# Eighteen chunks instead of sixteen, expert outputs scaled after the second product, and a split time-step projection

**Profiler page.** How to read it: one execution, slowest core, us unless ns; L and a number is a source line. 1 busy time by engine, 2 the same in 40 slices (tenths; PEclk the granted TensorE clock), 3 DMA queues, 4 the chain that set the end, 5 groups by cost and what they waited for, 6 DMA issues and landing times. The chain is left out here.

```text
span 768.4 us, 12485 instructions
## 1 busy us (share of the span) xinstructions
PE 718.1 (93%) x4267; PEld 431.2 (56%) x4267; DVE 542.0 (71%) x948; ACT 466.5 (61%) x574; POOL 257.8 (34%) x167
## 2 busy tenths in 40 slices
PE   6988999999999999999999999989899999989897
PEld 5765756464656555555646565554555555445463
DVE  3334748877786878777776877784888867787573
ACT  1045476767677575757666675666567676766442
POOL 1115424242434444433341434340534434242200
PEclk8899999999999999999999999999899999999999
DMA  4200026061432515160605234160350725060733
GB/s 99 65 14 1 27 54 190 0 197 59 133 123 78 178 54 200 38 215 13 239 33 171 80 96 147 36 194 27 95 162 20 218 84 163 17 226 2 227 127 116
DMA packets 60031, 81.04 MB, mean 105 GB/s; under 512 B 5530, under 2 KB 59726, under 8 KB 59982
## 3 DMA queue, kind: packets, MB, share of 16 engines
q1 hardware_dynamic: 59534, 79.88, 33.7%
q10 hardware_dynamic: 448, 0.53, 0.3%
HBM read 68.33 MB, written 4.33 MB: 95 GB/s over the span
## 5 line engine op out<-in xcount | busy, mean ns | idle before, releaser
L849 ACT ACTIVATE gl<-hid,vcol 128x944 f32<-128x944 f32 x128 | 134.2, 1048 | 96.1 <-PE hid L2186 72.7
L1545 DVE TENSOR_TENSOR gl<-gl,cwb 128x944 f32<-128x944 f32 x128 | 148.9, 1179 | 46.6 <-DMA cwb<-cw_rows 30.0
L2194 PE MATMUL ysum<-gl,w2s 128*64 128x472 f32 x512 | 125.0, 585 | 2.4 <-DVE gl L1545 2.3
L609 POOL TENSOR_TENSOR lnr<-lnve,nhalf 118x8 f32<-118x8 f32 x48 | 95.2, 1995 | 84.4 <-DVE lnve L1407 53.2
L619 POOL TENSOR_TENSOR u<-xc,u 128x944 f32<-128x944 f32 x32 | 73.0, 2296 | 123.8 <-ACT u L808 123.8
L624 POOL TENSOR_TENSOR bcl<-bcp,bch 128x472 fp32r<-128x472 f32 x32 | 41.2, 1298 | 141.7 <-ACT bch L837 141.7
L2186 PE MATMUL hid<-ah,w1h 64*128 64x472 f32 x256 | 67.0, 474 | 7.4 <-ACT gl L849 3.9
L614 POOL TENSOR_TENSOR lnr<-lnve,nhalf 118x8 f32<-118x8 f32 x16 | 27.2, 1701 | 118.3 <-DVE lnve L1413 118.3
L2194 PEld LDWEIGHTS ysum<-gl,w2s 128*64 128x64 f32 x512 | 29.3, 137 | 51.2 <-issue 37.6
L2129 PE MATMUL ring<-xc,wdt 128*128 128x472 f32 x128 | 57.4, 576 | 0.0
L2123 PE MATMUL ring<-xc,xpw 128*64 128x472 f32 x256 | 55.5, 566 | 0.1
(11 more groups left out here) (176 smaller groups left out, 1422.8 us busy)
## 6 DMA issues: line engine op xcount, KB each, us to landing
cwb<-cw_rows SPq DMA_DIRECT2D x128, 472.0 KB, 7.1
xs<-in_x_dram SPq DMA_DIRECT2D x16, 250.0 KB
cfd<-cf SPq DMA_DIRECT2D x16, 236.0 KB, 2.3
h2d<-h SPq DMA_DIRECT2D x16, 236.0 KB, 2.8
out_dram<-acc SPq DMA_DIRECT2D x16, 234.0 KB
w1f<-in_L_ffn_W_dram SPq DMA_DIRECT2D x2, 256.0 KB
cw_rows<-cwT SPq DMA_DIRECT2D x16, 29.5 KB, 1.6
wr_s<-in_L_tok_w_real_dram SPq DMA_DIRECT2D x1, 256.0 KB, 3.5
```

The source lines that it names most:

```text
L609: pool.tensor_tensor(lnr[:, i, :], lnve[:, i, :], nhalf[:, :], ALU.pow).then_inc(ln_r[i], 1)
L849: act.activation(both(gl[e % NGL]), hid[:, :, 0:W], ACT.Gelu, bias=b1c[:, e:e + 1]).then_inc(gelu_done, 2)
L1545: dve.tensor_tensor(both(gl[e % NGL]), both(gl[e % NGL]), cwb[:, e, :, :], ALU.mult).then_inc(prod_ready, 2)
L2194: mm = pe.matmul(YB[rows(p), 0:W], w2s[:, e, :], gl[e % NGL][:, half(p)], start=False, stop=(e == E - 1))
```

**Starting point.**

| | before |
|---|---|
| median of 3 runs | 768.16 us |
| the profiled execution | 770.24 us, span 768.4 us |
| PE busy | 718.1 us (93%) |
| DVE busy | 542.0 us (71%) |
| ACT busy | 466.5 us (61%) |
| POOL busy | 257.8 us (34%) |
| mean granted TensorE clock | 0.982 of full |

**Task.**

```python
w_eff = jnp.cos(phases)[None, None, :] * w_real - jnp.sin(phases)[None, None, :] * w_imag
y = lax.conv_general_dilated(jnp.transpose(x, (0, 2, 1)), w_eff, window_strides=(1,), padding='VALID', ...)
...
xc = silu(xs * conv_w[-1] + conv_b)                    # one step: only the last tap meets data
dt = softplus((xc @ xw)[..., :DT_RANK] @ dw + db)
y = dt * sum(B * C) * xc + dpar * xc                   # state starts at zero
y = y * silu(gate);  h = y @ ow + ob + res
...
for each expert:                                       # E = 8
    h = jax.nn.gelu(xf @ w1 + bb1, approximate=False)
    y = h @ w2 + bb2
    acc = acc + we[:, None] * y                        # we is zero outside the top 2
```

**Change tried.**

- Chunks: sizes 2, 2, 4 (fourteen times), 2, 2. A half chunk is 236 columns, and every operation takes the chunk's width. All engines' orders are written anew; the calls of keep_warm go from 165 to 117.
- Experts: GELU's output goes to W2 unscaled. Each expert's output is a finished sum in YB; VectorE adds b2 and multiplies by the weights (128x472) into one of four buffers, and GpSimd adds these up, starting from the residual. The matmul with b2 on split weights (and ScalarE's split of them) goes away; the weights are kept once instead of five times and are spread over 64 partitions per half with one width instead of 128 with two.
- Time step: the projection with wdt, an f32 matmul, becomes three fp32r matmuls, for which ScalarE rounds xc (xch) and VectorE takes the rest (xcl).
- The first block's residual is no longer added in PSUM by eight small matmuls, but turned into HEAD, copied by ScalarE, and added by VectorE.
- The rotated taps are computed on 64 partitions, the sine part on GpSimd; the phases are spread by a matmul.

```diff
     G = 4
-    NCH = B // G
+    SMALL = [2, 2]
+    SIZES = SMALL + [G] * ((B - 2 * sum(SMALL)) // G) + SMALL[::-1]
+    STARTS = [sum(SIZES[:c]) for c in range(len(SIZES))]
+    SHIFT = sum(SMALL) - len(SMALL) * G
+    NCH = len(SIZES)
...
+            def sine_weights():
+                pool.wait_ge(sin_ready, 1)
+                pool.wait_ge(imag_in, 16 * len(imag_loads))
+                for h in range(2):
+                    pool.tensor_tensor(wk2[:, h * KH:(h + 1) * KH, :], by_tap(wi_s, h), angle(1, h), ALU.mult)\
+                        .then_inc(sines_ready, 1)
+
...
+            def yadd(e, c):
+                w = width(c)
+                src, dst = (h2d if e == 0 else ya), (yh if e == E - 1 else ya)
+                pool.wait_ge(scaled, E * c + e + 1)
+                if e == 0:
+                    pool.wait_ge(h2d_in, 16 * (c + 1))
+                    reuse(pool, added, E * c)
+                else:
+                    pool.wait_ge(added, E * c + e)
+                if e == E - 1:
+                    reuse(pool, tok_done, c)
+                pool.tensor_tensor(dst[:, 0:w], ys[e % NYS][:, 0:w], src[:, 0:w], ALU.add)\
+                    .then_inc(added, 1)
+
...
+            def xc_hi(l, c):
+                act.wait_ge(xc_ready[l], 2 * c + 2)
...
+                act.copy(both(xch[l], c), both(xc[l], c)).then_inc(xh_done[l], 1)
...
-            def weight_halves(c):
-                act.wait_ge(cwT_done, c + 1)
-                reuse(act, b2_done, c)
-                act.copy(cwH[:, :], HID[1][0:3 * EP, 0:W]).then_inc(cwH_ready, 1)
...
+            def hn_copy(c):
+                act.wait_ge(hnt_done, c + 1)
+                reuse(act, h1_ready, c)
+                act.copy(h0n[:, 0:width(c)], HEAD[:, 0:width(c)]).then_inc(h0n_ready, 1)
+
+            def weight_rows(c):
+                act.wait_ge(cwT_done, c + 1)
+                reuse(act, cw_rows_in, 16 * c)
+                act.copy(cwT[:, 0:width(c)], YB[0:EP, 0:width(c)]).then_inc(cwT_ready, 1)
...
-            def product(e, c):
-                dve.wait_ge(gelu_done, 2 * E * c + 2 * e + 2)
-                dve.wait_ge(cwb_in[e], 16 * (c + 1))
-                dve.tensor_tensor(both(gl[e % NGL]), both(gl[e % NGL]), cwb[:, e, :, :], ALU.mult).then_inc(prod_ready, 2)
-
-            def expert_sum(c):
-                dve.wait_ge(y_done, E * (c + 1))
-                dve.wait_ge(h2d_in, 16 * (c + 1))
-                reuse(dve, tok_done, c)
-                dve.tensor_tensor(yh[:, :], YB[:, 0:W], h2d[:, :], ALU.add).then_inc(yh_ready, 1)
+                dve.tensor_tensor(cwt[:, 0:n, :], lpw[:, 0:n, :], lsel[:, 0:n, :], ALU.mult).then_inc(cw_ready, 1)
+
...
+            def xc_lo(l, c):
+                dve.wait_ge(xh_done[l], c + 1)
+                reuse(dve, dt_done[l], 2 * c)
+                dve.tensor_tensor(both(xcl[l], c), both(xc[l], c), both(xch[l], c).bitcast(F32), ALU.subtract)\
+                    .then_inc(xl_done[l], 1)
...
             def project_dt(l, h, c):
                 pe.wait_ge([bm_ready, bcp_ready][h][l], c + 1)
-                pe.matmul(RING[l][h][:, 0:W], wdt[:, l, :], xc[l][:, half(h)], start=True, stop=True)\
-                    .then_inc(dt_done[l], 1)
-
-            def spread_states(l, h, c):
+                if h == 0:
+                    pe.wait_ge(xl_done[l], c + 1)
+                for n, (w, v) in enumerate(((wdth, xch), (wdtl, xch), (wdth, xcl))):
+                    mm = pe.matmul(RING[l][h][:, 0:width(c)], w[:, l, :], v[l][:, half(h, c)],
+                                   start=(n == 0), stop=(n == 2))
+                mm.then_inc(dt_done[l], 1)
+
+            def spread_states(l, c):
                 pe.wait_ge(bcl_ready[l], c + 1)
-                pe.wait_ge(dt_ready[l], 2 * c + h + 1)
-                pe.matmul(RING[l][h][:, 0:W], onesr[rows(h), :], bch[l][rows(h), :], start=True, stop=False)
-                pe.matmul(RING[l][h][:, 0:W], onesr[rows(h), :], bcl[l][rows(h), :], start=False, stop=True)\
-                    .then_inc(spread_done[l], 1)
+                pe.wait_ge(dt_ready[l], 2 * c + 2)
+                for n, v in enumerate((bch, bcl)):
+                    for h in range(2):
+                        mm = pe.matmul(RING[l][h][:, 0:width(c)], onesr[rows(h), :], v[l][rows(h), 0:width(c)],
+                                       start=(n == 0), stop=(n == 1))
+                mm.then_inc(spread_done[l], 2)
...
-                if l == 0:
-                    pe.wait_ge(hn0_ready, c + 1)
-                    for n in range(NB):
-                        mm = pe.matmul(RING[0][0][rows(n % 2), cols(n // 2)], hn0[:, n * D:(n + 1) * D],
-                                       ident[0:U, 0:U], start=False, stop=(n >= NB - 2))
+                    mm = pe.matmul(RING[l][0][rows(h), 0:width(c)], ow[:, l, :], dt[l][:, half(h, c)], start=True, stop=True)
                 mm.then_inc(o_done[l], 1)
 
+            def turn_hn(c):
+                pe.wait_ge(hn0_ready, c + 1)
+                pe.wait_ge(al_ready[0], c + 1)
+                for g in range(size(c)):
+                    mm = pe.transpose(HEAD[:, cols(g)], hn0[:, g * 128:(g + 1) * 128], ident[0:U, 0:U])
+                mm.then_inc(hnt_done, 1)
...
             def expert_weights(c):
-                if first(c):
-                    pe.wait_ge(cwq_padded, 1)
                 pe.wait_ge(cw_ready, c + 1)
-                for g in range(G):
-                    mm = pe.transpose(HID[1][0:5 * EP, cols(g)],
-                                      cwq[:, g, :, :].rearrange("u s m -> u (s m)"), ident[0:U, 0:U])
+                reuse(pe, scaled, E * c)
+                if not isinstance(c, int) or c > 1:
+                    pe.wait_ge(acc_ready, c - 1)
+                for g in range(size(c)):
+                    mm = pe.transpose(YB[0:EP, cols(g)],
+                                      cwt[:, 2 * g:2 * g + 2, :].rearrange("u n e -> u (n e)"), ident[0:U, 0:U])
                 mm.then_inc(cwT_done, 1)
-
-            def expert_bias(c):
-                pe.wait_ge(cwH_ready, c + 1)
-                reuse(pe, acc_ready, c)
-                pe.matmul(YB[:, 0:W], b2r[:, :], cwH[:, :], start=True, stop=False).then_inc(b2_done, 1)
...
             def expert_out(e, c):
+                if e == 0:
+                    pe.wait_ge(cwT_ready, c + 1)
+                else:
+                    pe.wait_ge(scaled, E * c + e)
+                if e == TOKENS_AT:
+                    reuse(pe, acc_ready, c)
+                pe.wait_ge(gelu_done, 2 * E * c + 2 * e + 2)
                 for p in range(2):
-                    pe.wait_ge(prod_ready, 2 * E * c + 2 * e + p + 1)
-                    mm = pe.matmul(YB[rows(p), 0:W], w2s[:, e, :], gl[e % NGL][:, half(p)],
-                                   start=False, stop=(e == E - 1))
+                    mm = pe.matmul(YB[rows(p), 0:width(c)], w2s[:, e, :], gl[e % NGL][:, half(p, c)], start=True, stop=True)
                 mm.then_inc(y_done, 1)
 
             def tokens(c):
-                pe.wait_ge(yh_ready, c + 1)
-                for g in range(G):
+                pe.wait_ge(added, E * (c + 1))
+                if not isinstance(c, int) or c + 1 < NCH:
+                    pe.wait_ge(scaled, E * (c + 1) + TOKENS_AT)
+                for g in range(size(c)):
                     mm = pe.transpose(YB[0:U, g * 128:(g + 1) * 128], yh[:, cols(g)], ident[:, :])
                 mm.then_inc(tok_done, 1)
```

More of the change, by code:

```diff
@@ L291, in rows, with size, start, width @@
             return slice(p * D, (p + 1) * D)
[L293 to L297, removed]
+        def size(c):
+            return SIZES[c] if isinstance(c, int) else G
+        def start(c):
+            return STARTS[c] if isinstance(c, int) else c * G + SHIFT
+        def width(c):
+            return size(c) * U
+        def both(a, c):
+            return a[:, :].rearrange("d (h w) -> d h w", h=2)[:, :, 0:width(c)]
+        def half(p, c):
+            return slice(p * W, p * W + width(c))
+        def pair(b, c):
+            return b[:, :, 0:width(c)]
         def cols(g):
@@ L308, in audio_tower, with angle, by_tap @@
         block = ctx.enter_context(nc.Block())
[L310 to L318, removed]
+        def angle(n, h):
+            return cs[:, n, h * KH:(h + 1) * KH].rearrange("o (k a) -> o k a", a=1).broadcast_to([COUT, KH, CIN])
+        def by_tap(w, h):
+            return w.rearrange("o (i k) -> o k i", k=K)[:, h * KH:(h + 1) * KH, :]
+        real_loads = [(wr_s, w_real.rearrange("o i k -> o (i k)"))]
+        imag_loads = [(wi_s, w_imag.rearrange("o i k -> o (i k)"))]
         layer_loads = [
@@ new lines, in cw_in @@
+            def cw_in(q, c):
+                landed, free = held(16 * (c + 1)), held(E * (c - 1) + 2 * q + 2) if not first(c) else 0
+                if q == 0:
+                    sp.wait_ge(cw_rows_in, landed)
+                reuse(sp, scaled, free)
+                for p in range(2):
```

(288 more changed lines are left out.)

2531 lines of the change are left out of this document (1256 added, 1275 removed).

**Forecast.** The prediction took TensorE to bound the kernel and summed 768 - 22 (less work) + 8 (half chunks) - 15 (smaller ends) + 5 (new waits) = 744 us, between 725 and 768.

**Outcome.** Run time went up by 5.4%.

| | before | after |
|---|---|---|
| median of 4 runs | 768.21 us | 808.43 us |
| ratio, 95% interval | | 1.0536 (1.0455 to 1.0617) |
| profiled execution, span | 770.24, 768.4 us | 806.64, 804.8 us |
| PE busy | 718.1 us | 716.3 us |
| DVE busy | 542.0 us | 539.4 us |

The kernel moves the other way from the forecast, and outside its range. A measured time is the median over all executions of a kernel, while a ratio leaves out those in a slower state that the chip sometimes takes, which matters only for the run with sixteen whole chunks. TensorE's busy time hardly changes; it is not busy for 804.8 - 716.3 = 88.5 us, against 50.3 before, and that difference, 38.2 us, is about the whole loss.

What follows compares the result with a forecast made beforehand.

Steps and rivals of the forecast that it cites:

- TensorE bounds the kernel: Whole kernel: TensorE busy 718.1 of 768.4 us, about 668 us of it real work, about 100 us idle or filled.
- 22 us less work on TensorE: TensorE's matmuls: time step 9 us less, b2 matmul 7.1 us gone, residual 6 us less; together -22 us.
- +5 us for new waits: Experts: each output occupies the only bank until VectorE has read it, so TensorE waits; +5 us allowed.
- the broadcast halves: Transfers: the broadcast by DMA halves; no time was given for it.
- The way to slower that was named: Experts: W2 matmul, scaling, next W2 matmul stall TensorE 0.3 us more per expert, 38 us; slower by over 1%: chance 0.08.
- the gains of 22 and 15 us: Two terms of the sum: 22 us less TensorE work, and 15 us less from filling and draining in smaller steps.
- Half chunks +8, smaller ends -15: Half chunks: two more passes cost +8 us; filling and draining in smaller steps, 48 fewer dummy calls, gives -15 us.
- The 25 ns per matmul: Half chunks: about 25 ns of each of some 150 matmuls does not shrink, in four half chunks; +8 us, an estimate.
- The other engines stay below TensorE: Other engines: GpSimd comes to some 420 us, ScalarE to some 505; VectorE's product falls from 148.9 to 91 us, xc adds 37.

**Why the prediction was wrong.**

The main cause of the slowdown is the order of SyncE's transfers. In the loop of the kernel before, the load of x goes out second in a pass, 30 us before TensorE asks for that x. In the changed loop it goes out behind the copy of the second block's output, behind the experts' weights and behind the store of a finished chunk. So x reaches TensorE 3.2 to 3.7 us late in four of the five passes and once more behind the loop, with five shorter waits 24.6 us in all, and behind such a wait the granted clock was seen at 0.50 (1.2 GHz) where the loop otherwise has 1.00: W2's pair of products takes 1.84 us there and 1.01 elsewhere. With nothing changed but the place of eight of those loads, the kernel took 781.9 us, ratio 1.010 (1.004 to 1.017) instead of 1.054 (1.046 to 1.062): 0.043 of 0.054, some 33 us of 40.

Step by step:

- "TensorE bounds the kernel": right, and the reason that everything else counted. But the sum was made of its work alone. In both kernels PE is busy for about the same time (718.1 and 716.3 us); the loss is in 38 us more in which it is not.
- "22 us less work on TensorE": borne out in the loop, and there without gain. With x early, and so at full clock, two chunks in the loop need 78.5 us of PE against 81.2 before, 1.36 us per chunk, which would be 22 us over 16. But the idle time in the same stretch rose from 3.2 to 6.1 us, and the two chunks took 84.65 us against 84.45. Over the whole kernel the work did not fall even then: without the dummy matmuls PE is busy for 668.6 us with x early and for 668.2 in the kernel before. How much of that is the half chunks and how much is matmuls at half clock outside the loop was not separated. Of the parts, the time step gave 57.4 - 50.6 = 6.8 us where 9 were forecast, partly at half clock (with x early, at full clock, two chunks take 6.50 us against 7.20); the residual's eight small matmuls went from 15.7 to 9.8 us, as forecast.
- "+5 us for new waits": this is the step that failed. TensorE was idle for 38 us more, not 5. The step looked at one new wait, for the bank that holds an expert's output, and put every other at nothing without a reason; the largest, 24.6 us, was for x. The change rewrote SyncE's order too: the copy, the weights, the store, then the load. The prediction said of the transfers only that the broadcast halves. There are fewer bytes indeed (81.04 MB became 49.61), which is of no help to a transfer that is issued late.
- The way to slower that was named, the chain of W2's product, scaling and next product, at 782 us: it exists (W2's product waited 2.3 us for VectorE before, 22.0 after, and 28.4 with x early), but it is the smaller part, and not by the cost of its links. That the kernel with x early takes 781.9 us is a coincidence with that forecast: the gains of 22 and 15 us that stand in the sum behind the 782 did not come. With the scaling and the additions cut to a quarter of their columns the scaling fell from 704 to 336 ns, and these waits only from 22.0 to 21.1 us; the one execution took 800.5 us (ratio 1.037), some 13 us less. Once in each pass of the loop VectorE waits 1.5 to 2.5 us for the weights from memory while the only bank is held; with x early, 20.0 of the 28.4 us stand right behind such a wait of VectorE.
- "Half chunks +8, smaller ends -15": this failed too, though it is not what turned the sign; no gain came of it. The 25 ns per matmul behind the 8 us came from no row and were not measured; in the changed kernel W2's pair takes 0.62 us on a half chunk and 1.01 on a whole one. Sixteen whole chunks in the changed kernel gave 1.057 (1.045 to 1.069), the same. With x early the chunk behind the 12th sequence begins 7 us sooner than before (98.5 us against 105.9), and that is gone by the one behind the 16th (148.2 against 147.2); the stretch from the 60th sequence to the end takes 169 us against 156, which is all that this kernel is behind in its trace (781.2 against 768.4 us). One whole chunk at the end in place of two half ones brought the last down to 161 and the ratio from 1.010 to 1.008, with intervals that overlap. Counting the dummy matmuls that the new order leaves out (busy 49.9 us before, 36.7 after) told nothing of how long the ends last.
- The other engines stay below TensorE: right for their shares (VectorE 67%, ScalarE 66%, GpSimd 52%). ScalarE came to 530 us where some 505 were forecast, and the rest of xc took VectorE 54 us where 37 were. Undoing the split of the time step, which takes about 54 us from VectorE, made nothing faster (ratio 1.058, 1.051 to 1.065).

What stays open: with x early the kernel is 1.0% above before where 3% below was forecast. TensorE then waits 28.4 us for scaled outputs, 8.7 us for the time step (8.3 of them in the last stage) and 8.3 us for the rest of xc. No run removed these at their root, with an earlier trip of the weights, a second bank or another order at the end, so what each costs is not shown. In the kernel before, x loaded later came only 0.7 to 1.1 us late in the loop, too little to price a wait of 3.5 us there.

**What to carry to other kernels.**

Where one engine is busy for 93% of the time, read a rewritten order of transfers as carefully as the arithmetic: for each load, ask which waits stand ahead of it in its queue and when the bound engine will want the data; here the places of eight loads in one queue's order cost more (33 us) than the work on TensorE that was to be saved (22 us). A stall of the bound engine has to be priced with the matmuls at half clock behind it: here, where two waits for x took 6.7 us in two chunks, loading x early saved 11.5 us, of which 3.8 us were matmuls at half clock. And a saving on the bound engine counts only where its next inputs come earlier by as much.

**What the runs showed of the hardware.**

- A wait of 3.5 us of TensorE was followed by a stretch at a granted clock of 0.50, and so was one of 1.54 us (0.50 from 236 to 238 us); waits of 0.67 to 1.06 us in the loop of the kernel before, with x loaded later, were not. The wait need not be for a DMA: behind one of 4.16 us for a scaled output, at 175 us of the changed kernel, W2's pair took 1.84 us as well. And its length alone does not decide: behind one of 2.05 us for a scaled output, at 260 us, the granted clock stayed at 1.00.
- Operations of VectorE with two inputs in SBUF and operations of GpSimd that read SBUF were longer where they overlapped. VectorE's subtraction xcl (two inputs in SBUF, 128x944) takes 1706 ns on average, where the product of before, of the same shape and also from SBUF, took 1179. At 289 us two of them take 3.87 us together, and in the same microseconds GpSimd's additions take 2.10 us each, against 1.20 at other times:

```profile
282.18 1.20 POOL L637 TENSOR_TENSOR ya<-ys,ya 128x472 f32<-128x472 f32 x1 [4.48 <-DVE ys L1787]
287.84 2.29 POOL L605 TENSOR_TENSOR u<-xc,u 128x944 f32<-128x944 f32 x1 [4.47 <-ACT u L941]
290.10 2.10 POOL L637 TENSOR_TENSOR ya<-ys,ya 128x472 f32<-128x472 f32 x1
292.15 2.10 POOL L617 TENSOR_TENSOR hc<-h,cfd 128x472 f32<-128x472 f32 x1
```

```profile
289.32 3.87 DVE L1793 TENSOR_TENSOR xcl<-xc,xch 128x944 fp32r<-128x944 f32 x2
```

The Trainium skill, "SBUF — State Buffer", section "SBUF: two separate sides", states why: a VectorE operation with two inputs in SBUF and a GpSimd operation that reads SBUF take one shared pair of ports by turns, whole instructions at a time. The trace agrees: each of GpSimd's two additions is longer by about 0.9 us, and the subtractions by about 0.7 us each.
